# VectorE's order in the last stage: weight splits placed before the next unit's spline

**Trace summary.** How to read it: one execution, slowest core, us unless ns; L and a number is a source line. 1 busy time by engine, 2 the same in 40 slices (tenths; PEclk the granted TensorE clock), 3 DMA queues, 4 the chain that set the end, 5 groups by cost and what they waited for, 6 DMA issues and landing times.

```text
span 402.3 us, 5037 instructions
## 1 busy us (share of the span) xinstructions
PE 377.7 (94%) x1856; PEld 296.0 (74%) x1856; DVE 351.1 (87%) x436; ACT 264.5 (66%) x273; POOL 34.3 (9%) x109
## 2 busy tenths in 40 slices
PE   4999719999999999999999999999999999999993
PEld 2446507888888888787888888887777777777782
DVE  8999989888876788999899999889999899989254
ACT  2759955566555889976686866777657786755213
POOL 5100110000000000101010101001010101010000
PEclk9999957999999999999999999999999999999999
DMA  7950096000000029455646555623322553723102
GB/s 258 317 166 2 1 172 195 0 2 0 2 0 0 2 74 369 118 145 161 193 117 164 151 159 155 200 63 102 108 81 77 143 159 117 233 76 103 53 28 98
DMA packets 23466, 45.90 MB, mean 114 GB/s; under 512 B 1846, under 2 KB 2058, under 8 KB 23442
## 3 DMA queue, kind: packets, MB, share of 16 engines
q0 software_dynamic: 11872, 23.01, 21.6%
q1 hardware_dynamic: 11570, 22.57, 16.8%
HBM read 43.02 MB, written 2.56 MB: 113 GB/s over the span
## 4 chain that ended last, share of the span: by engine, by line
PE 83%; DVE 13%; issue 2%; DVEq 0%; POOL 0%; ACT 0%; POOLq 0%
PE PS L1189 62%; PE PS L1145 18%; DVE oh L421 5%; DVE still L435 3%; PE PS L1127 3%; PE PS L1155 1%; DVE xl L444 1%; DVE ex L678 0%; DVE scrap L650 0%; DVE bend L459 0%; DVE ex L681 0%; ACT xr L957 0%; DVEq L606 0%; DVE st L772 0%; DVE xr L767 0%
## 5 line engine op out<-in xcount | busy, mean ns | idle before, releaser
L1189 PE MATMUL PS<-wh,s 128*128 128x512 f32 (+1 forms) x720 | 224.6, 392 | 0.1
L1189 PEld LDWEIGHTS PS<-wh,s 128*128 128x128 f32 (+1 forms) x720 | 133.4, 185 | 33.1 <-issue 1.5
L1189 PE MATMUL PS<-wl,s 128*128 128x512 f32 (+1 forms) x360 | 141.1, 392 | 0.0
L1189 PEld LDWEIGHTS PS<-wl,s 128*128 128x128 f32 (+1 forms) x360 | 66.8, 185 | 15.3
L944 ACT ACTIVATE s<-v 128x1280 fp32r<-128x1280 f32 (+1 forms) x32 | 40.0, 1250 | 44.5 <-DVE v L750 25.9
L927 ACT ACTIVATE v<-xt,bias 128x1280 f32<-128x1280 f32 (+1 forms) x32 | 42.9, 1339 | 18.4 <-DVE s L760 17.2
L744 DVE SCALAR_TENSOR_TENSOR v<-v,v 128x1280 f32<-128x1280 f32 (+1 forms) x32 | 46.5, 1454 | 5.1 <-ACT v L930 5.1
L750 DVE SCALAR_TENSOR_TENSOR v<-v,v 128x1280 f32<-128x1280 f32 (+1 forms) x32 | 46.8, 1461 | 3.3
L760 DVE SCALAR_TENSOR_TENSOR s<-v,s 128x1280 fp32r<-128x1280 f32 (+1 forms) x32 | 46.5, 1454 | 3.6 <-ACT s L944 3.6
L412 POOL DMA_DIRECT2D wh<-in_splT x32 | 22.9, 717 | 276.7 <-PE PS L1189 180.0
L746 DVE SCALAR_TENSOR_TENSOR v<-v,v 128x1280 f32<-128x1280 f32 (+1 forms) x32 | 46.5, 1453 | 0.0
(11 more groups left out here) (138 smaller groups left out, 351.4 us busy)
## 6 DMA issues: line engine op xcount, KB each, us to landing
wh<-in_splT POOLq DMA_DIRECT2D x32, 512.0 KB, 4.1
wring<-in_splT SPq DMA_DIRECT2D x21, 512.0 KB, 3.9
xt<-in_xT SPq DMA_DIRECT2D x1, 2500.0 KB, 11.8
xh<-in_x POOLq DMA_DIRECT2D x1, 2304.0 KB, 10.0
out<-xr SPq DMA_DIRECT2D x9, 256.0 KB
wh<-in_baseT POOLq DMA_DIRECT2D x4, 512.0 KB, 5.4
xl<-in_x POOLq DMA_DIRECT2D x1, 1536.0 KB, 13.5
wring<-in_baseT SPq DMA_DIRECT2D x3, 512.0 KB, 4.4
```

What stands on the lines that cost most here:

```text
L1189: m = e.matmul(PS[0:rows(w), w % 8, :], sx[:, ic, tl * 128:tl * 128 + rows(w)], wx[:, ic, :], start=first and n == 0, stop=last and n == 2)
```

**Old kernel.**

| | before |
|---|---|
| median of 3 runs | 404.09 us (403.91 to 404.68) |
| profiled execution's own time | 404.09 us |
| span of its profile | 402.3 us |
| PE busy | 377.7 us (94%) |
| DVE (VectorE) busy | 351.1 us (87%) |
| ACT (ScalarE) busy | 264.5 us (66%) |
| chain that ended last, by engine | PE 83%, DVE 13% |
| `low_weights` (L642), x24 | 29.3 us busy, 1220 ns each |
| `spline` (L744, L746, L750), x32 each | 1453 to 1461 ns each |
| `base_low` (L760), x32 | 1454 ns each |
| `wh` from splT, issue to landing | 4.1 us (median) |

**Reference program.**

```python
HW = h @ W
e = leaky_relu(s[row] + t[col])            # s, t = HW @ a, both halves
att = softmax of e over each row
agg = segment_sum(att[:, None] * h[col], row)
basis = b_splines(agg, grid)               # 8 cubic basis functions per input
out = silu(agg) @ base_w.T + einsum('nip,oip->no', basis, spline_w)
x = layernorm(x + out)
```

**Change tried.**

`low_weights(u)` moves from behind `spline(u + 1)` to before it, behind `base_low(u - 1)`. At the start of the stage `spline(3)` now comes before `low_weights(2)`, and `low_weights(3)` follows it. No instruction is added or dropped.

```diff
             spline(2)
             base_low(1)
             base_low(2)
+            spline(3)
             low_weights(2)
-            spline(3)
+            low_weights(3)
             for u in range(4, NU + 1):
                 if u < NU:
                     spline(u)
-                low_weights(u - 1)
                 base_low(u - 1)
+                if u < NU:
+                    low_weights(u)
                 if u - 1 == HU:
                     residual(0)
                     residual(1)
```

**Effect.** Slower: a run takes 0.7% more time than it did.

The changed kernel took 406.22 us (median of 6 runs, 405.97 to 407.87) against 403.84 us before (403.49 to 404.68) on the same chip: +2.4 us, ratio 1.007 with a 95% interval of 1.0048 to 1.0092. In a second comparison the whole change took 407.83 us (median of 4 runs) against 404.20, a ratio of 1.0081 (1.0052 to 1.011); the two intervals overlap. Apart from that second comparison, the changed kernel was measured in 36 executions, the six and the profiled one among them: their median is 406.58 us (405.38 to 409.38). That is 2.4 us more than the median of the six, so its profile shows more loss than a typical execution has.

The account below looks back on a forecast made before the run. The prediction took TensorE to bound the last stage, with VectorE feeding it with hardly any lead at first. Its terms, 1.1 + 1.3 = 2.4 us of loss, gave 406.5 us, range 405.0 to 408.3, with slower at 0.86.

Parts of the forecast that it names:

- first term: Start of the last stage: unit 2's split, moved behind spline 3, is no longer free; units 3 to 7 inherit +1.1 us.
- Second term: Second group: unit 21's split waits 3.3 us for its DMA; corrections of units 23 and 24 come 1.0 and 0.3 late.
- TensorE sets the end, so a late start is paid in full: Last stage: TensorE's 990 products run almost without wait from 168.17 to 396.04 us, so any later start counts fully.
- a slow one only as a risk: Second group: a landing as slow as the one holding the split at 353.61 would make the loss more; no size given.
- No gain was hidden in it: Ahead of spline 10: VectorE's 1.41 us wait for ScalarE is filled but already hidden, so a gain elsewhere is small.

**Why the prediction was right, and which term was mis-sized.**

The forecast was 406.5 us, slower than before, as the sum of a first term of 1.1 and a second of 1.3; 406.22 us was measured against 403.84, and 407.83 against 404.20 in a second comparison. Below, a split is `low_weights`, which reads a weight matrix that a DMA loads, and a correction is `base_low`, the low part that TensorE waits for ahead of a unit.

- **The main cause of the slower kernel.** The change takes VectorE's lead away in two places, and TensorE, which runs without a break otherwise, pays in full. Early on, the split of unit 2 leaves a gap that it filled for nothing and comes behind the spline of unit 3: with that swap alone the kernel took 405.48 us against 404.21. In the second group of rows two splits, those of units 21 and 29, come to weights that have not landed (they waited 2.58 and 1.81 us), with the spline and the correction that TensorE waits for behind them: with the new order in that group alone it took 406.45 us against 404.20, and with these two splits put back 404.15.
- **TensorE sets the end, so a late start is paid in full: right.** Before, 990 products ran from 168.17 us to the end in one piece; after, the last piece has 210, with a DMA and a split ahead of it in the chain.
- **First term, 1.1 us, for the split moved out of the gap behind ScalarE's square: right.** TensorE waited 1.00 us for the split of unit 2, and the correction of unit 3 ended 1.07 us later on the stage's clock, 1.09 with the swap alone. The swap alone cost 1.3 us (interval 0.9 to 2.1). Its profile also has an idle time of 0.35 us over the usual inside a spline, which the kernel before doesn't show and whose cause is open; as it stands too in the profile of the kernel with the two splits put back, which took 404.15 us against 404.20, it isn't shown to cost anything.
- **Second term, 1.3 us, for the split of unit 21 that meets its DMA and makes units 23 and 24 late: the mechanism held, the size did not.** The wait was put at 3.3 us and measured 2.58, because the time to landing already counts from the start of the issue and the 0.72 us of issue had been added to it; units 23 and 24 lost 0.54 + 0.32 = 0.86 us, not 1.3.
- **The step that failed is the landing time of the later matrices.** The sum took 4.1 us for every landing and named a slow one only as a risk. Matrix 29 took 7.5 us, in the changed kernel and again with the new order in the second group alone. VectorE came to its split 5.75 us behind the issue, so a landing of 4.1 would not have been waited for. Its load was issued at 336.61 us, a store of results at 336.83 and a load of the exact weights at 337.24. In the kernel before, that store and that load went at 328.58 and 328.98, about 5 us ahead of matrix 29; with the new order but no waits for weights they went at 327.93 and 328.33. So VectorE's own waits had moved them beside it. Unit 29 lost 1.55 us by that, and unit 27, behind a split that waited 4.85 us, another 0.19, so the second group costs 2.6 us in the profile and 2.25 in the timed runs, about twice the term. The Trainium skill, DMA: Bandwidth & Descriptors, "Issuing engines are not separate DMA queues", says that transfers started from different engines run on the same 16 DMA engines and interleave. The 7.5 us of three transfers at once, against 4.1 typical, agrees with that.
- **Why the sum still came out: partly luck.** The first term was right, and the second, measured alone, cost 2.25 us and not 1.3 (interval 1.5 to 2.9). The parts measured alone, 1.3 for the early swap and 2.3 for the new loop order, add to 3.6, yet the changed kernel took 2.4 us more in the first comparison (interval 1.9 to 3.7) and 3.6 in the second (2.1 to 4.4), and the median of 36 executions is 406.58 us, about the forecast. So a typical execution of the whole change seems to lose less than its parts alone suggest, and that made up for the second term; the intervals are too wide to be sure of it, and no run shows a reason. A small share may be that the new loop order alone is itself late at the start, by 0.37 us at the correction of unit 3.
- **The rival reading of the profile, that ScalarE's high parts come late, is out.** The profile's list of waits puts 6.3 us of the idle time ahead of TensorE's weight loads down to them. With VectorE's new order untouched and only the later weight loads left out, the kernel took 404.65 us against 404.21, and the stalls of units 16 to 29 were gone; the early delay stayed, and made the stage 1.1 us longer in the profile. With these loads left out of the old order the kernel took 404.54 us, so it isn't that fewer transfers speed up the stage by themselves.
- **No gain was hidden in it: right.** VectorE's wait of 1.41 us for ScalarE ahead of the spline of unit 10 did vanish, and a wait of 2.37 us for weights ahead of the split of unit 9 took its place, both hidden under TensorE.

Open: in both profiles of the whole change unit 16 starts 1.0 to 1.4 us late, behind landings of 7.2 and 6.8 us; with the loop order alone it did not. Both profiles are of slow executions, 408.61 and 409.08 us. How often that stall comes in the others isn't known, and it may be what makes the 36 executions of the whole change spread over 4.0 us, where the kernel before spreads over 1.4.

**What to carry to other kernels.**

On an engine that works in order, an instruction that needs a DMA belongs behind the work that needs none and that others wait for: moved up, its wait is laid on everything behind it. The Trainium skill, DMA: Bandwidth & Descriptors, "Rules for kernel authors", advises to issue a DMA early, compute, and wait on its semaphore late; the two splits put back, 406.45 against 404.15 us, agree. A gap that an engine must wait out anyway is worth the length of what fills it, so before moving an instruction, look for what it hides in now, and ask of each transfer what else is issued in the same microsecond.

**What the runs showed of the hardware.**

A 512 KB load mostly took 3.9 to 4.3 us from issue to landing in the kernel before. With a second 512 KB load issued within 0.3 us of it, as after the change (231.04 and 231.08 us), it took 4.6 to 5.4 us in 11 of 13 cases in three profiles, and 6.0 and 6.8 in the other two; and with a 256 KB store and a second load within 0.7 us behind it 7.3 to 7.5 us, in four profiles. Where the store had been issued 0.06 to 0.21 us ahead of it and the second load stood within 0.4 us behind, it took 5.7 to 5.9, in five profiles. One pair 0.32 us apart (244.64 and 244.96 us) took 7.2 us with no third transfer issued beside it, and the same matrix took the 6.8 in the other profile of the whole change; that stays unexplained.

Of these waits the profile names no DMA: seven idle times of VectorE, 13.5 us, stand as "issue", and TensorE's stalls as waits for ScalarE. The time to landing of the single load is what showed whom they belonged to.
